# Windowed attention on plain fp32 queries and keys in SBUF, with value blocks made once per 128 keys

### What does this kernel compute?

```
h = layernorm(x) * (1 + ca) + sa
q, k, v = h @ Wq + bq, h @ Wk + bk, h @ Wv + bv      # 16 heads of 8
scores = q k^T / sqrt(8), -1e30 where |query - key| > half
out = (softmax(scores) @ v) @ W_o (per head) @ Wfc + bfc
x = x + ga * out
h = layernorm(x) * (1 + cb) + sb
x = x + gb * top-2 of 8 experts (128 -> 512 -> 128) of h
```

### What was edited?

Queries and keys are kept once, in fp32, in SBUF, features in partitions (`qT`, `kT`); `q_scr`, `kst`, the splitting and the stacking are gone. A score matmul contracts the 32 partitions of one head group, over the 152 keys that can lie in the band of 32 queries, instead of 128 partitions and 256 keys. One PSUM part holds two head groups for half of the queries, each in a bank of its own, and its matmuls alternate between them; the mask matmul has 32 contraction rows as well. GpSimd's query block has 4 x 128 columns for a tile and not 16 x 128. Value blocks are made once per 128 keys and kept in a ring of three; a tile of queries uses two of them. TensorE's attention loop is written out, not rolled.

```diff
-        kst = sb("kst", [P, HG, T + 2 * HALO], F32R, attn)
+        kT = sb("kT", [P, T + 2 * HALO], F32, attn)
+        qT = sb("qT", [P, T], F32, attn)
+        qbd = [sb(f"qbd{u}", [P, 4, 4 * QB], F32, attn) for u in range(RING)]
+        vrep = [sb(f"vrep{u}", [P, SB, D], F32, attn) for u in range(RING)]
+        vbd = [sb(f"vbd{u}", [P, SB, D], F32, attn) for u in range(RING)]
...
+            def spread_queries(e, t, u):
+                return e.tensor_tensor(qbd[u][:, :, :].rearrange("p q (h t) -> p q h t", h=4),
+                                       qT[:, bass.ds(t * P, P)].rearrange("p (q a t) -> p q a t", q=4, a=1).broadcast_to([P, 4, 4, QB]),
+                                       strided(eqd[:, :], 0, [[0, 4], [1, 4], [0, QB]]), ALU.mult)
...
                 def group(j):
-                    sent(e, j)
                     e.wait_ge(t_k, j + 1)
-                    e.activation(khi[j // 2 % 2][:, j % 2, :], pK[:, :], ACT.Identity, bias=bk_sb[:, 0:1]).then_inc(a_k, 1)
+                    e.activation(kT[:, HALO + j * GRP:HALO + (j + 1) * GRP], pK[:, :], ACT.Identity, bias=bk_sb[:, 0:1]).then_inc(a_k, 1)
...
-                    e.wait_ge(t_q, j + 1)
-                    e.activation(qhl[j % 2][:, 0, :], pQ[:, :], ACT.Identity, bias=bqs[:, 0:1]).then_inc(a_q, 1)
+                    if j < AQ:
+                        e.wait_ge(t_q, j + 1)
+                        e.activation(queries_of(j), pQ[:, :], ACT.Identity, bias=bqs[:, 0:1]).then_inc(a_q, 1)
...
-                    for n in stacks(j, 0):
-                        e.wait_ge(t_stk, n + 1)
-                        e.activation(*stacked(n), ACT.Copy).then_inc(a_stk, 1)
...
-                    e.wait_ge(v_qlo, j + 1)
-                    e.dma_start(q_scr[:, :, :, tok:tok + GRP].rearrange("k g r t -> (g r) k t"), qhl[j % 2][:, :, :].bitcast(F32)).then_inc(d_qs[j % 2], 16)
...
-                    for q in range(4):
-                        e.matmul(scored(j, hg)[:, q * KW:(q + 1) * KW], qbd[u][:, hg, q, :],
-                                 kst[:, hg, bass.ds(tok, KW)], start=q % 2 == 0, stop=False, skip_group_check=True)
-                        if q % 2:
-                            m = (i * 2 + u) % TPB
-                            mm = e.matmul(strided(scored(j, hg)[:, 0:1], (q - 1) * (KW + QB), [[KW + QB, 2], [1, WIN]]), identb[:, :],
-                                          masks[:, bass.ds(m, 1), (q - 1) * WIN:(q + 1) * WIN].rearrange("p a w -> p (a w)"),
-                                          start=False, stop=True, skip_group_check=True)
+                    a, x = gi // 2 * 2, gi % 2 * 2
+                    for f in range(2):
+                        for n in range(2):
+                            of_head = slice(QB * (a + n), QB * (a + n + 1))
+                            e.matmul(scored(j, gi)[:, n * BANK + f * SPAN:n * BANK + (f + 1) * SPAN], qbd[j % RING][of_head, x + f, :],
+                                     kT[of_head, bass.ds(tok + ((x + f) * QB + EDGE), SPAN)], start=f == 0, stop=False, skip_group_check=True)
+                    for n in range(2):
+                        of_head = slice(QB * (a + n), QB * (a + n + 1))
+                        mm = e.matmul(scored(j, gi)[:, n * BANK:n * BANK + 2 * SPAN], rep[of_head, :],
+                                      masks[of_head, bass.ds(m, 1), x * SPAN:(x + 2) * SPAN].rearrange("p a w -> p (a w)"),
+                                      start=False, stop=True, skip_group_check=True)
                     mm.then_inc(t_s.sem, 1)
...
-                rounds(e, NT, SPANS, step, head=1)
+                for t in range(NT):
+                    step(t // 2, t % 2, t % SPANS)
```

More of the change, by code:

```diff
@@ L27 @@
 KBLK = KW // QB
-MOVED = ((2, 3), (2, 3), (3,), ())
+SB = P // QB
+SETS = NT + 1
+RING = 3
 GRP = 512
@@ L32 @@
 SPAN = WIN - 2 * EDGE
+BANK = 512
 BIG = 1e30
@@ L236, in build @@
         adist = s1("adist", [P, WIN])
[L237 to L242, removed]
+        wqs = s1("wqs", [P, D])
+        wk_sb = s1("wk_sb", [P, D])
+        wv_sb = s1("wv_sb", [P, D])
+        hT = [s1(f"hT{u}", [P, GRP]) for u in range(2)]
+        vn = [s1(f"vn{u}", [P, 4, D]) for u in range(2)]
+        cvr = s1("cvr", [P, D])
+        bfc_bc = s1("bfc_bc", [P, D])
+        mint = s1("mint", [P, WIN], BF16)
+        bqs = s1("bqs", [P, 1])
+        bk_sb = s1("bk_sb", [P, 1])
+        sa_t = s1("sa_t", [P, B])
+        ca_t = s1("ca_t", [P, B])
+        rstd = s1("rstd", [P, NT])
+        nmr = s1("nmr", [P, NT])
+        eqg = s1("eqg", [P, 4])
+        eqq = s1("eqq", [P, 4])
+        st_den = s1("st_den", [P, D])
+        prT = [sb(f"prT{u}", [P, HG, 4 * WIN], F32, attn) for u in range(2)]
+        vbd = [sb(f"vbd{u}", [P, SB, D], F32, attn) for u in range(RING)]
+        eqh = sb("eqh", [P, 4], F32, attn)
+        eqd = sb("eqd", [P, 4], F32, attn)
+        rep = sb("rep", [P, P], BF16, attn)
+        st_row = sb("st_row", [P, 4, D], F32, attn)
+        wc = sb("wc", [P, D], F32, attn)
+        wcg = sb("wcg", [P, B + 1, D], F32, attn)
         nmax = sb("nmax", [P, 4 * HG], F32, attn)
@@ L251, in build @@
         tload = sb("tload", [1, 1], F32, attn)
[L252 to L273, removed]
         with ExitStack() as two:
+            pm1 = pb(two, "pm1", [P, GRP])
+            pm2 = pb(two, "pm2", [P, GRP])
+            ps_m = pb(two, "ps_m", [P, GRP])
+            ps_f = pb(two, "ps_f", [P, GRP])
             pTr = pb(two, "pTr", [P, GRP])
@@ L296, in build @@
-            a_hT, a_k, a_q, a_v, a_stk = sem("a_hT"), sem("a_k"), sem("a_q"), sem("a_v"), sem("a_stk")
+            N_CON = 10
+            v_hn, v_q = sem("v_hn"), sem("v_q")
+            t_tr, t_k, t_q, t_v = sem("t_tr"), sem("t_k"), sem("t_q"), sem("t_v")
+            a_hT, a_k, a_q, a_v = sem("a_hT"), sem("a_k"), sem("a_q"), sem("a_v")
             p_mod = sem("p_mod")
-            d_ks = [sem(f"d_ks{u}") for u in range(2)]
-            d_qs = [sem(f"d_qs{u}") for u in range(2)]
             d_vs = [sem(f"d_vs{u}") for u in range(2)]
-            STACKS = [(j, k) for j in range(NG) for k in range(HG) if k not in MOVED[j // 2]]
@@ L302, in build @@
[L302 to L315, removed]
@@ L317, in load_values, with drained @@
-            def load_values(e, i, u):
-                tok = i * (2 * P) + u * P
+            d_v = [sem(f"d_v{u}") for u in range(RING)]
+            p_vb = Count(sem("p_vb"), 1)
+            p_qb = Count(sem("p_qb"), 1)
+            t_s = Count(sem("t_s"), 4)
+            t_o = Count(sem("t_o"), 1)
+            AQ = NG // 2
+            def drained(e, j):
+                e.wait_ge(a_q, min(j, AQ))
+                if j > AQ:
+                    e.wait_ge(v_q, j - AQ)
+            def load_values(e, s, u):
@@ L320, in load_values @@
                 for r in range(4):
-                    src = v_scr[bass.ds(tok, KW), :].rearrange("(n k) d -> k n d", k=QB)
+                    src = v_scr[bass.ds(s * P, P), :].rearrange("(n k) d -> k n d", k=QB)
                     e.dma_start(vrep[u][QB * r:QB * r + QB, :, :], src).then_inc(d_v[u], 16)
[L324 to L331, removed]
@@ L383, in floor, with copied @@
                     own()
-                def group(j, beside_q=None, beside_k=None):
-                    sent(e, j)
[L387 to L399, removed]
-                        e.wait_ge(t_stk, n + 1)
-                        e.tensor_copy(*stacked(n)).then_inc(v_stk, 1)
+                def copied(j):
+                    e.wait_ge(t_q, j + 1)
+                    e.tensor_scalar(queries_of(j), pQ[:, :], bqs[:, 0:1], None, ALU.add).then_inc(v_q, 1)
                 def last_tokens():
@@ L445, in signal @@
                 def signal():
[L446 to L447 removed]
+                    e.wait_ge(t_w, 1)
+                    step("al5", e.tensor_scalar(sc[:, 7:8], ps_f[0:1, 0:1], 1.0 / (B * D), None, ALU.mult))
                     own()
@@ L480, in band @@
                 def band():
-                    e.wait_ge(t1, 6)
-                    step("half2", e.tensor_copy(half[:, :], ps_m[:, 0:1]))
+                    e.wait_ge(t_w, 2)
+                    step("half2", e.tensor_copy(half[:, :], ps_f[:, 0:1]))
                     own()
@@ L548, in qkv_vector @@
                 step("bdoT", e.tensor_copy(bdoT[:, :], ps_m[:, 0:D]))
-                group(1, last_normalised, fluctuation)
+                last_normalised()
                 e.wait_ge(a1, 7)
                 scales(16, 24, "r3")
+                e.wait_ge(ld_x[3], 16)
+                sums(24, 32)
+                variances(24, 32, "var4")
+                fluctuation()
+                e.wait_ge(a1, 8)
+                scales(24, 32, "r4")
                 e.wait_ge(t1, 3)
                 step("wc", e.tensor_copy(wc[:, :], ps_m[:, 0:D]))
-                group(2, weight, signal)
-                variances(24, 32, "var4")
-                group(3, router_rows)
-                e.wait_ge(a1, 8)
-                scales(24, 32, "r4")
```

(183 more changed lines are left out.)

255 lines of the change are left out of this document (82 added, 173 removed).

### What does the profiler show before the change?

The page is one execution under the profiler, slowest core; times in us unless marked ns, Lnnn a source line. Parts: engine busy times, 40 slices in busy tenths (PEclk is TensorE's granted clock), DMA queues, the critical chain, the costliest instruction groups (busy, mean ns, idle before and its releaser), DMA issues.

```text
span 537.5 us, 18144 instructions
## 1 busy us (share of the span) xinstructions
PE 478.3 (89%) x5024; PEld 394.0 (73%) x5025; DVE 400.9 (75%) x1057; ACT 390.8 (73%) x1602; POOL 377.0 (70%) x354
## 2 busy tenths in 40 slices
PE   7988689999989989999998989929899999999946
PEld 5655577777777777777777544419899999999946
DVE  6886489999999999999999686844655555568704
ACT  3666389999989989989998878615556565699730
POOL 4866199898888898888893147777777776545540
PEclk9899789999999999999999799968999999999978
DMA  8699744444444444444440575224334324522316
GB/s 224 151 265 259 222 108 113 107 111 118 120 117 117 111 106 108 108 98 115 117 99 2 179 188 124 83 72 123 84 108 105 95 84 126 181 68 73 112 62 211
DMA packets 105516, 66.80 MB, mean 124 GB/s; under 512 B 16910, under 2 KB 98070, under 8 KB 105338
## 3 DMA queue, kind: packets, MB, share of 16 engines
q1 hardware_dynamic: 99674, 56.62, 40.6%
q0 software_dynamic: 4544, 9.38, 5.0%
q10 hardware_dynamic: 1248, 0.20, 0.2%
HBM read 43.45 MB, written 19.83 MB: 118 GB/s over the span
## 4 chain that ended last, share of the span: by engine, by line
PE 52%; ACT 17%; DVE 10%; issue 7%; SPq 5%; DMA 5%; POOL 3%; DVEq 0%; ACTq 0%; POOLq 0%
ACT pr L1053 15%; PE pAm L1837 13%; PE pSpm L1845 6%; PE pS L1081 6%; PE pScm L1845 6%; PE pO L937 5%; PE pRF L948 3%; PE pS L1085 3%; DVE prT L962 3%; PE pAm L1762 3%; DMA q_scr<-qhl 3%; DVE nmax L1116 2%; SPq L801 2%; POOL xs L1397 2%; DMA x_all<-in_L_attn_x 1%
## 5 line engine op out<-in xcount | busy, mean ns | idle before, releaser
L1053 ACT ACTIVATE pr<-pS,nmax 128x152 f32<-128x152 f32 x512 | 191.8, 394 | 21.5 <-DVE nmax L1116 21.1
L1510 ACT ACTIVATE act<-pAm,w1t 128x128 f32<-128x128 f32 x312 | 89.4, 375 | 57.4 <-PE pAm L1837 56.4
L900 POOL TENSOR_TENSOR qbd<-qst,eqd 128x2048 fp32r<-128x2048 f32 x32 | 115.2, 3600 | 5.3 <-issue 3.5
L1081 PE MATMUL pS<-kst,qbd 128*128 (+1 forms) x512 | 115.9, 338 | 2.7 <-POOL qbd L900 1.5
L1053 ACT ACTIVATION_READ_ACCUMULATOR pr<-pS,nmax 128x1 f32 x512 | 109.2, 213 | 0.0
L1407 POOL DMA_INDIRECT y_scr<-ys,si x78 | 76.8, 984 | 43.7 <-PE pAm L1837 24.7
L1116 DVE TENSOR_REDUCE nmax<-pS 128x4 f32<-128x608 f32 x128 | 97.1, 759 | 10.7 <-ACT pr L1053 5.2
L1081 PEld LDWEIGHTS pS<-kst,qbd 128*128 128x128 f32 x512 | 84.2, 198 | 13.8 <-POOL qbd L900 1.6
L1123 DVE STREAM_TRANSPOSE prT<-pr 128x640 f32<-128x640 f32 x96 | 81.1, 845 | 8.5 <-ACT pr L1053 2.1
L1837 PE MATMUL pAm<-hgT,w1t 128*128 128x128 f32 x624 | 84.1, 279 | 1.7 <-DVE w1t L1651 1.7
L1085 PE MATMUL pS<-masks,identb 128*128 (+1 forms) x256 | 81.2, 317 | 0.0
(11 more groups left out here) (275 smaller groups left out, 751.2 us busy)
## 6 DMA issues: line engine op xcount, KB each, us to landing
vrep<-v_scr SPq DMA_DIRECT2D x128, 128.0 KB, 2.8
qst<-q_scr SPq DMA_DIRECT2D x128, 64.0 KB, 2.2
hg<-xs SPq DMA_DIRECT2D x78, 65.0 KB
q_scr<-qhl SPq DMA_DIRECT2D x8, 512.0 KB, 4.5
h_all<-y_scr SPq DMA_DIRECT2D x16, 256.0 KB, 4.6
v_scr<-vn SPq DMA_DIRECT2D x8, 256.0 KB, 3.1
w_all<-in_L_ffn_W SPq DMA_DIRECT2D x2, 1024.0 KB, 8.0
out<-h_all SPq DMA_DIRECT2D x16, 128.0 KB
```

The source lines that it names most:

```text
L900: return e.tensor_tensor(qbd[u][:, :, :, :].rearrange("p g q (h t) -> p (g q) h t", h=4), strided(qst[u][:, :, :], 0, [[QB, 4 * HG], [0, 4 ...
L1053: e.activation(pr[:, hg, q * WIN + EDGE:q * WIN + EDGE + SPAN], scored(j, hg)[:, lo:lo + SPAN], ACT.Exp, bias=nmax[:, k:k + 1], scale=-1.0 ...
L1081: e.matmul(scored(j, hg)[:, q * KW:(q + 1) * KW], qbd[u][:, hg, q, :], kst[:, hg, bass.ds(tok, KW)], start=q % 2 == 0, stop=False, skip_gr ...
L1510: e.activation(ac(u)[:, k, :], pU[u % W][:, k, :], ACT.Relu, bias=w1t[u // 2 % 4][:, u % 2, FF + D + k:FF + D + k + 1]).then_inc(a_up.sem, 1)
```

### What were the times without the change?

| what | value |
|---|---|
| median time | 538.74 us |
| profiled execution, its own time | 539.58 us |
| its span | 537.5 us |
| mean granted TensorE clock | 0.956 |
| TensorE matmul busy | 478.3 us (89%) |
| VectorE busy | 400.9 us (75%) |
| ScalarE busy | 390.8 us (73%) |
| GpSimd busy | 377.0 us (70%) |
| mean DMA rate | 124 GB/s |

### Faster or slower?

Slower: a run takes 21.7% more time than it did.

The changed kernel took 654.73 us (median of 10 runs, 652.57 to 656.52) against 537.53 us for the kernel before (536.32 to 540.07): a ratio of 1.2173, with a 95% interval from 1.2148 to 1.2199. The prediction was 509 us with a range from 495 to 526 us.

The account below looks back on a forecast made before the run. The prediction took the query chain before the first scores and a loop with nearly every engine full, then held by VectorE and ScalarE, as bounds: 538.7 - 21 - 9 = about 509 us, range 495 to 526 us.

Parts of the forecast that it names:

- the clock of 1.00 in the loop: Attention loop: TensorE's granted clock, 1.00 in the profile before, was taken to stay so after the change.
- the slower case: Attention loop: gaps cost TensorE its full clock, 6 us a tile become 9, kernel about 583 us; slower at all: 0.06.
- the narrower scores: Attention loop: score matmuls go from 256 columns to 152, taking 1 us a tile off TensorE.
- The first stage: Up to the first score matmul: the query chain goes, scores start near 49 us instead of 70.7, 21 us less.
- The loop at full clock: Attention loop: 0.28 us a tile saved, at most 0.55, with VectorE and ScalarE still full; 9 us over 32 tiles.
- The cost of plain fp32: Score matmuls in the loop: fp32 should cost no more, 279 ns for 128 columns against 338 for a score matmul now.

### Why was the prediction wrong?

**The main cause.** The new score and mask matmuls contract 32 partitions and so fill 32 of TensorE's 128 rows. With them TensorE lost its full clock at the start of the loop and did not get it back: the granted clock stood at 0.50 for some 355 us, although TensorE had no idle time. A tile became bound by TensorE at 11.45 us, against 7.06 us before. With the same number of score matmuls contracting all 128 rows the clock was 1.00 and the kernel took 568.1 us in place of 654.7. The other way round, the kernel before with only 32 of the 128 rows contracted in its scores and masks stayed at 0.50 through the loop and took 697.6 us in place of 537.1. The kernel before and this shortened form of it both began the loop at 0.50, with score matmuls at the same pace, and only the one with 128 rows got back to 1.00, so the rows made the difference. Few rows don't exclude a full clock: lifted once by a burst of full-height matmuls in the middle of the loop, it stayed at 1.00 for the other half, and the kernel took 588.3 us.

**The step that failed.** The prediction carried the clock of 1.00 in the loop over from the trace before. It named only gaps on TensorE as what could cost it, and gave a slower kernel 6 chances in 100 in all. The runs showed the loss without such gaps: TensorE was busy throughout the half-clock loop, and with the 1.34 us of idle time at its start filled with low matmuls, down to 0.17 us, the kernel still took 653.9 us. The trace before held a hint: after the hand-over from the projections its loop got the clock back twice, near 67 and 75 us, so the clock there came and went, and the change took three quarters of the rows from that loop's score and mask matmuls. The Trainium skill ("TensorE: Matmul & The Clock Gate", section "What's actually happening") says that the gate follows how busy the engine has recently been. This case's trace doesn't bear that out where busy means busy time: TensorE was busy 50.00 of 50 us at half clock.

**The price in the slower case** was also too small: the prediction said 6 us of TensorE's work would become 9 us a tile at half clock, 1.5 times, for 583 us. With 32 extra full-height matmuls in the middle of the loop its second half ran at 1.00, and there TensorE was busy 81.34 of 86 us, that is 6.5 of the 6.83 us of a tile. At half clock the same work took 11.45 us, about 1.8 times, and the kernel 654.7 us. The prediction had also taken 1 us a tile off TensorE's work for the narrower scores: it was 6.6 us before (37.17 of 40 us, at 7.06 us a tile) and 6.5 us after, at full clock in both, so nearly nothing came off.

**The first stage** was forecast to give 21 us and gave 20.2 us: the first scores start at 42.4 in place of 62.5 us. The size came out by luck: the prediction took 70.7 us as the start before, which is where the second tile starts, and 49 us as the start after, so both ends were too late by 8.2 and 6.6 us. It had ScalarE set the pace there; from 20 to 40 us of the kernel after ScalarE was busy 13.8 us and TensorE 18.7 us.

**The loop at full clock** was forecast to give 0.28 us a tile, as VectorE and ScalarE would still bound it. In the run with the burst in the middle, the second half of the loop ran at 1.00 with 6.83 us a tile against 7.06 us before: 0.23 us. VectorE and ScalarE were busy 81.48 and 81.96 of 86 us there, as the prediction said they would be, so this term was about right and never came to bear. From this, an estimate: 32 tiles of 6.83 us are 218.6 us, and 42.4 + 218.6 + 248.8 is about 510 us. No run of the changed kernel held the clock through the loop, so this time isn't shown.

**The cost of plain fp32** was misread. The row of 279 ns is one instruction, and an fp32 matmul is two of them, so the score instructions doubled. What kept this from costing more at full clock is that matmuls of two alternating row groups overlap: eight instructions start within 0.62 us, against 1.24 us with all rows contracted. The weight loads did not shrink with the rows: 184 ns on average for 32 x 128 (with the burst in the middle) against 190 ns for 128 x 128 (with all rows contracted), both at full clock. The Trainium skill ("TensorE: Matmul & The Clock Gate", section "Step-by-step: what each phase is for") says so too: the time of a load goes by its columns, not its rows. The traces agree, 184 against 190 ns.

**What stays open.** After the burst in the middle of the loop the low matmuls kept the clock for 109 us (one run, 588.3 us); after the same burst before tile 2, on another chip, they lost it within 10 us (654.8 us in four runs). So low matmuls can hold a full clock for a while, and few rows alone don't say when it falls. The runs don't tell whether the chip, the moment or something else decides. Full rows in the masks alone did not bring the clock back (682.0 us), and full rows in the scores alone were enough to keep it (568.1 us); how many full-height matmuls it takes was not tried. Nor do the runs separate the number of rows as such from the amount of the array that is at work over a stretch. The runs of 568.1, 588.3 and 697.6 us are single ones; their distances from the kernels they belong to, 66 us and more, are far above the few us between runs of one kernel.

### What carries over to other kernels?

Before cutting matmuls down to few contraction rows, price them at half clock as well: if TensorE's work in the stage, nearly doubled, exceeds the next engine's, the change can lose much more than it saves. Here TensorE's work at full clock, 6.5 us a tile, lay just under the 6.83 us that a tile took with VectorE and ScalarE in front; at half clock, 1.8 times as long, it was 11.45 us and set the pace alone. In a profile with TensorE busy all the time read the clock row first; a full busy row is no evidence for a full clock.

### What did the runs show of the hardware that was not expected?

- The granted clock follows more than TensorE's busy time. With 32-row scores and masks it stayed at 0.50 at 100% busy; with 128-row scores and 32-row masks it was 1.00 at 99.7% busy (49.85 of 50 us).
- More work can take less time: 32 added full-height matmuls, 5.9 us of TensorE's time, made the kernel 66 us faster in one run (588.3 us), and the same 32 at another place, on another chip, made no difference (654.8 us).
- The full clock can be lost without an idle stretch: near 47 us with the idle stretch before it cut to 0.17 us, and between 74 and 75 us in the kernel with the burst before tile 2, after nothing longer than 0.37 us.
- With 32 rows in its scores and masks the kernel before never got back to full clock in the loop (0.50 from 62 us on); with 128 rows, at the same pace of matmuls, it did near 67 us and again near 75 us.
